# An expert MLP with layer norm and rotation: Gelu rows and the norm's row in PSUM, two engines' lists laid out by quarters of a sequence

**Profile.** One profiled execution on the slowest core, in us unless ns is written; L12 is line 12 of the kernel. 1 busy time (PEld: TensorE's weight loads), 2 busy tenths in 40 slices (PEclk: granted clock), 3 DMA queues, 4 the chain that ended last, 5 costly groups with the idle time before them and its releaser, 6 DMA issues.

```text
span 3021.5 us, 54615 instructions
## 1 busy us (share of the span) xinstructions
PE 2744.7 (91%) x12306; PEld 1220.8 (40%) x12307; DVE 2377.5 (79%) x5177; ACT 887.4 (29%) x1433; POOL 1603.3 (53%) x1619
## 2 busy tenths in 40 slices
PE   2888999889999989998999999999889989999998
PEld 1333444334444434433444444444334433444443
DVE  4688878877778887888877888878887788877777
ACT  4222332223332223322333222222223222233332
POOL 4879727973017974479700478706876479700000
PEclk9899999999999999999999999999999999999999
DMA  4546445655444655546544446545465546534343
GB/s 161 139 115 166 114 132 123 161 129 126 87 101 126 159 132 128 132 111 170 118 108 91 125 114 170 128 105 142 121 153 142 132 105 164 123 87 91 80 94 70
DMA packets 742560, 375.89 MB, mean 124 GB/s; under 512 B 682816, under 2 KB 682944, under 8 KB 733824
## 3 DMA queue, kind: packets, MB, share of 16 engines
q1 hardware_dynamic: 677568, 173.95, 29.9%
q0 software_dynamic: 25984, 130.29, 13.2%
q10 hardware_dynamic: 38976, 71.32, 7.3%
HBM read 174.13 MB, written 33.55 MB: 69 GB/s over the span
## 4 chain that ended last, share of the span: by engine, by line
PE 29%; DVE 29%; DMA 23%; issue 11%; DVEq 6%; ACTq 1%; POOL 1%; ACT 1%; SPq 0%; POOLq 0%
DMA xbuf<-in_x 16%; PE z_ps L825 15%; PE o_ps L841 14%; DVE h L638 7%; DMA hT<-h 5%; DVEq L195 3%; DVE xbuf L671 2%; DVE hid L627 2%; DVE x L632 2%; DVE ln L665 2%; DVE ln L667 2%; DVE xbuf L654 1%; DVE y L686 1%; DVE turned L683 1%; DMA xT<-x 1%
## 5 line engine op out<-in xcount | busy, mean ns | idle before, releaser
L825 PE MATMUL z_ps<-wi,xT 128*128 x6096 | 1449.0, 389 | 173.3 <-DMA xT<-x 119.5
L841 PE MATMUL o_ps<-wo,hT 128*128 x6144 | 1423.8, 382 | 47.7 <-DMA hT<-h 35.0
L825 PEld LDWEIGHTS z_ps<-wi,xT 128*128 128x128 f16 x6096 | 607.8, 100 | 945.7 <-issue 287.9
L841 PEld LDWEIGHTS o_ps<-wo,hT 128*128 128x128 f16 x6144 | 605.0, 98 | 791.0 <-issue 86.2
L471 ACT ACTIVATE hid<-hid 128x512 f32<-128x512 f32 x512 | 322.0, 629 | 1507.4 <-DVE hid L627 1506.2
L638 DVE SCALAR_TENSOR_TENSOR h<-hid,tok,h 128x512 f16<-128x512 f32 x512 | 494.4, 966 | 43.5 <-ACT h L479 31.0
L405 POOL TENSOR_TENSOR wi<-staged 128x512 f32<-128x512 f32 x112 | 133.8, 1195 | 650.1 <-DVE xbuf L648 639.1
L479 ACT ACTIVATE h<-hid,tok 128x512 f16<-128x512 f32 x512 | 369.6, 722 | 281.1 <-DMA hT<-h 262.0
L627 DVE SCALAR_TENSOR_TENSOR hid<-z_ps,tok,bi_all 128x512 f32<-128x512 f32 x512 | 382.2, 747 | 80.1 <-DVE y L686 28.1
L338 POOL TENSOR_SCALAR staged<-staged,wscale 128x512 f32<-128x512 f32 x224 | 197.7, 883 | 20.9
L646 DVE TENSOR_SCALAR ln<-inv,ex 128x1 f32 (+1 forms) x128 | 27.3, 214 | 211.5 <-issue 173.8
(11 more groups left out here) (124 smaller groups left out, 1771.3 us busy)
## 6 DMA issues: line engine op xcount, KB each, us to landing
staged<-in_L_cond_Wi POOLq DMA_DIRECT2D x56, 1024.0 KB, 5.7
staged<-in_L_cond_Wo POOLq DMA_DIRECT2D x56, 1024.0 KB, 6.1
xbuf<-in_x ACTq DMA_DIRECT2D x128, 256.0 KB, 2.7
out<-y ACTq DMA_DIRECT2D x128, 256.0 KB, 2.2
hT<-h SPq DMA_TRANSPOSE x512, 3.1
bi_all<-in_L_cond_bi POOLq DMA_DIRECT2D x7, 1024.0 KB, 7.5
wi<-in_L_cond_Wi SPq DMA_DIRECT2D x4, 1024.0 KB, 8.7
wo<-in_L_cond_Wo ACTq DMA_DIRECT2D x4, 1024.0 KB, 11.7
```

The costliest lines, as they stand in the source:

```text
L825: last = t.matmul(z_ps[:, n, :], xT16[:, j, a, k, :], wi16[:, bass.ds(b, 1), w, k, cs], start=(k == 0 and (a, w) == PASSES[0]), stop=(k == ...
L841: last = t.matmul(o_ps[:, j, :], hT16[:, n, a, c, :], wo16[:, bass.ds(b, 1), w, n * GC + c, :], start=(n == 0 and c == 0 and (a, w) == PAS ...
```

**Timings so far.**

| | us |
|---|---|
| median of 3 runs | 3019.91 (3019.14 to 3029.54) |
| profiled execution | 3023.2 |
| its span, first to last instruction | 3021.5 |
| TensorE busy, granted clock | 2744.7 (91%), 0.97 |
| VectorE busy | 2377.5 (79%) |
| GpSimd busy | 1603.3 (53%) |
| ScalarE busy | 887.4 (29%) |

**Task.**

```
Wi_b, bi_b, Wo_b, bo_b, g_b, be_b = (v[expert_idx] for v in (Wi, bi, Wo, bo, gamma, beta))
h = gelu(einsum('bsh,bhi->bsi', x, Wi_b) + bi_b, approximate=False)      # 512 -> 2048
o = einsum('bsi,bih->bsh', h, Wo_b) + bo_b                               # 2048 -> 512
r = o + x
y = (r - mean(r)) * rsqrt(var(r) + 1e-12) * g_b + be_b
# groups of four features, angles theta and phi of the sequence:
out = [y0*ct + y1*st, -y0*st + y1*ct, y2*cp + y3*sp, -y2*sp + y3*cp]
```

**Modification.**

- `hid` and `turned` go. z stays in its PSUM bank: `z_bank` writes back into `z_ps`, the Gelu works there in place, and the high and low halves read the bank. TensorE may overwrite a bank once the low half is taken (new semaphore `s_free`, raised by an engine NOP behind each low half).
- The residual goes to a PSUM row `r_ps` instead of back into `xbuf`, and the layer norm works on it there. `xbuf` has 5 buffers instead of 6, `h16` four instead of two.
- The root starts from another constant and has 9 steps instead of 11.
- The rotation is shared: ScalarE writes `r_ps` times its cosine to `y` in two operations over pairs of features (`turn_own`), VectorE adds the partner times the sine in four operations over every fourth feature (`rotate`).
- The lists: VectorE scales the next x first, takes its low half behind z0 and the low half of quarter 3 of the sequence before, has the moments in front of z1, the root and the norm in front of z2, and the rotation at the end. ScalarE fetches two ahead behind quarter 1, sums squares at the end, stores y one turn later, and makes its part of the rotation behind quarter 2.
- Scratch of the start, which lay in `hid`, lies in `hT16`.

```diff
-    XB = 6
-    HB = 2
+    XB = 5
...
-        hid = sb("hid", [P, I])
-        h16 = sb("h16", [P, HB, 2, BANK], F16)
+        h16 = sb("h16", [P, NB, 2, BANK], F16)
...
-        turned = sb("turned", [P, H])
-        rot = sb("rot", [P, S, 8])
+        rot = sb("rot", [P, S, 6])
...
-        sq_ps = pb("sq_ps", [P, BANK])
+        r_ps = pb("r_ps", [P, H])
...
             def gelu_bank(s, k, n):
-                hb = hid[:, n * BANK:(n + 1) * BANK]
+                bank = z_ps[:, n, :]
                 act.wait_ge(s_z, s * NB + n + 1)
-                a.activation(hb, hb, ACT.Gelu).then_inc(s_gelu, 1)
+                a.activation(bank, bank, ACT.Gelu).then_inc(s_gelu, 1)
                 act.wait_ge(s_gelu, s * NB + n + 1)
...
-                if n >= HB:
-                    act.wait_ge(s_hT[n - HB], (s + 1) * 16)
-                elif not isinstance(s, int) or s >= 1:
-                    act.wait_ge(s_hT[n - HB + NB], s * 16)
-                a.activation(h16[:, n % HB, 0, :], hb, ACT.Copy, scale=HSCALE[k]).then_inc(s_hhi, 1)
+                if not isinstance(s, int) or s >= 1:
+                    act.wait_ge(s_hT[n], s * 16)
+                a.activation(h16[:, n, 0, :], bank, ACT.Copy, scale=HSCALE[k]).then_inc(s_hhi, 1)
+
+            half = lambda ap, j: ap.rearrange("p (d f) -> p d f", f=4)[:, :, 2 * j:2 * j + 2]
+
+            def turn_own(s):
+
+                for j in range(2):
+                    last = a.activation(half(y[:], j), half(r_ps[:], j), ACT.Copy,
+                                        scale=rot[:, bass.ds(s, 1), j:j + 1].rearrange("p a n -> p (a n)"))
+                last.then_inc(s_turn, 1)
...
+                if there(s, -3, inner):
+                    act.wait_ge(s_y, (s - 2) * 16)
...
-                v.scalar_tensor_tensor(out=hid[:, hb], in0=z_ps[:, n, :], scalar=ZS,
+                v.scalar_tensor_tensor(out=z_ps[:, n, :], in0=z_ps[:, n, :], scalar=ZS,
...
-                hb = slice(n * BANK, (n + 1) * BANK)
                 dve.wait_ge(s_hhi, s * NB + n + 1)
-                v.scalar_tensor_tensor(out=h16[:, n % HB, 1, :], in0=hid[:, hb], scalar=HSCALE[k], in1=h16[:, n % HB, 0, :],
+                v.scalar_tensor_tensor(out=h16[:, n, 1, :], in0=z_ps[:, n, :], scalar=HSCALE[k], in1=h16[:, n, 0, :],
                                        op0=ALU.mult, op1=ALU.subtract).then_inc(s_hlo[n], 1)
+                v.engine_nop().then_inc(s_free, 1)
...
-                xr = row(xbuf, s % XB)
-                v.scalar_tensor_tensor(out=xr, in0=o_ps[:, k, :], scalar=os, in1=xr, op0=ALU.mult, op1=ALU.add).then_inc(s_res, 1)
+                v.scalar_tensor_tensor(out=r_ps[:], in0=o_ps[:, k, :], scalar=os, in1=row(xbuf, s % XB),
+                                       op0=ALU.mult, op1=ALU.add).then_inc(s_res, 1)
...
+            def rotate(s):
+
+
+                every = lambda ap, j: ap.rearrange("p (d f) -> p f d", f=4)[:, j, :]
+                dve.wait_ge(s_turn, s + 1)
+                for to, of, sine in ((0, 1, 2), (1, 0, 3), (2, 3, 4), (3, 2, 5)):
+                    last = v.scalar_tensor_tensor(out=every(y[:], to), in0=every(r_ps[:], of),
+                                                  scalar=row(rot, s, slice(sine, sine + 1)),
+                                                  in1=every(y[:], to), op0=ALU.mult, op1=ALU.add)
+                last.then_inc(s_done, 1)
...
-                pe.wait_ge(s_z, (s - 1) * NB + n + 1)
+                pe.wait_ge(s_free, (s - 1) * NB + n + 1)
```

More of the change, by code:

```diff
@@ L486, in iteration @@
             def iteration(s, k, inner=False):
-                ahead, here = there(s, 1, inner), there(s, 0, inner)
-                if there(s, 2, inner):
-                    fetch_x(s + 2, k)
+                ahead, here, last = there(s, 1, inner), there(s, 0, inner), there(s, -2, inner)
                 if ahead:
-                    sum_x(s + 1, 1 - k)
+                    act.wait_ge(s_xT, (s + 1) * 16)
                 if here:
@@ L495, in iteration @@
                     hi_x(s + 1)
+                if there(s, -3, inner):
+                    store(s - 3)
                 if here:
-                    for n in range(1, NB):
-                        gelu_bank(s, k, n)
-                if there(s, -2, inner):
-                    store(s - 2)
+                    gelu_bank(s, k, 1)
+                if there(s, 2, inner):
+                    fetch_x(s + 2, k)
+                if there(s, -3, inner):
+                    act.wait_ge(s_y, (s - 2) * 16)
+                if here:
+                    gelu_bank(s, k, 2)
+                elif last:
+                    act.wait_ge(s_ln, s - 1)
+                if last:
+                    turn_own(s - 2)
+                if here:
+                    gelu_bank(s, k, 3)
+                if there(s, 2, inner):
+                    sum_x(s + 2, k)
             raws = [w[:, 1].rearrange("p a k n -> p (a k n)").bitcast(F32) for w in (wi16, wo16)]
@@ L543, in _ @@
             pipeline(act, iteration)
+            store(S - 1)
             act.wait_ge(s_y, 16 * S)
@@ new lines, in root @@
+                step(v.tensor_scalar(rstd, rstd, t, None, ALU.mult))
+                step(v.tensor_scalar(t, rstd, rstd, var, ALU.mult, ALU.mult))
+                step(v.tensor_scalar(os, t, 0.375, -1.25, ALU.mult, ALU.add))
+                step(v.tensor_scalar(t, t, os, 1.875, ALU.mult, ALU.add))
+                step(v.tensor_scalar(rstd, rstd, t, None, ALU.mult))
+            def normalise(s, b):
+                step(v.scalar_tensor_tensor(out=r_ps[:], in0=r_ps[:], scalar=mean, in1=row(bgb_all, b, (1, slice(None))),
+                                            op0=ALU.subtract, op1=ALU.mult))
+                v.scalar_tensor_tensor(out=r_ps[:], in0=r_ps[:], scalar=rstd, in1=row(bgb_all, b, (2, slice(None))),
+                                       op0=ALU.mult, op1=ALU.add).then_inc(s_ln, 1)
@@ L701, in iteration @@
                     b, r = slot_value(dve, BUF, s, 1), slot_value(dve, RANK, s, E - 1)
+                if ahead:
+                    scale_x(s + 1)
                 if last:
@@ L707, in iteration @@
                     scale_h(s, k, b)
+                    z_bank(s, 0, b)
+                if back:
+                    lo_group(s - 1, 1 - k, NB - 1)
+                if ahead:
+                    lo_x(s + 1)
                 if last:
@@ L710, in iteration @@
                 if here:
[L711 to L715 removed]
+                    z_bank(s, 1, b)
+                    lo_group(s, k, 0)
                 if last:
@@ L781, in _ @@
             dve.wait_ge(s_tabp, 2)
-            for col, src, sign in ((0, 0, 1), (1, 0, 1), (2, 1, 1), (3, 1, 1), (4, 2, -1), (5, 2, 1), (6, 3, -1), (7, 3, 1)):
+            for col, src, sign in ((0, 0, 1), (1, 1, 1), (2, 2, 1), (3, 2, -1), (4, 3, 1), (5, 3, -1)):
                 step(v.tensor_scalar(rot[:, :, col], o_ps[:, 0, src * S:(src + 1) * S], float(sign), None, ALU.mult))
```

62 lines of the change are left out of this document (17 added, 45 removed).

**Forecast.** VectorE's list was taken to set the turn, stretched beside GpSimd. 21.1 - 2.6 - 0.5 + 1.55 + 1.4 + 0.3 = 21.25 us, times 124, plus 79 x 0.235, start and tail, gave 2825 us, range 2755 to 2895.

**After the run.** The kernel now needs 7.3% less time.

The changed kernel takes 2803.61 us (median of 4 runs, 2799.49 to 2804.59), the kernel before 3022.14 in the same runs: a ratio of 0.9271, 95% interval 0.9251 to 0.9291. The profiled execution took 2803.09 around a span of 2801.4. The forecast was 2825, with a range from 2755 to 2895.

What follows compares the result with a forecast made beforehand.

Steps and rivals of the forecast that it cites:

- The stage that costs, and why: Beside a busy GpSimd, VectorE operations with two SBUF inputs stretch; 79 turns take 24.1 us against 21.1 undisturbed.
- The new rotation: Four VectorE operations of 128 elements, 0.45 us each: +1.55 us a turn, between 1.15 and 2.75.
- The new wait of L652 for ScalarE: VectorE waits for ScalarE's Gelu and high halves before the low half of x: +1.4 us a turn.
- The operands in PSUM: VectorE's inputs moved to PSUM: 0 undisturbed, upper end 0.06 us; disturbed, only L652 stretches, +0.235 in 79 turns.
- The NOPs: Four engine NOPs behind VectorE's low halves: 0.1 us each for three, +0.3 a turn, bounds 0 and 0.2 each.
- The 2.82 of issue is split, not shortened: 0, within 0.4 either way: Head of VectorE's list: moving two of three register loads behind the last rotation operation saves no time.
- VectorE's list still sets the turn: The forecast's main case, chance 0.51: VectorE's list, at 20.8 to 21.7 us, stays the turn's limit.
- The first rival: TensorE sets the pace at 20.65 us a turn, VectorE's list being shorter: 2755 us, chance 0.22.
- GpSimd's preparation: One expert's weights take GpSimd 272.6 us of a 330.4 us stay; at 20.65 a turn about 16 stay spare.
- TensorE's wait for the transpose of x: TensorE's 119.5 us of waiting should go, since the low half of x moves ahead of z1.
- The slow stepped rotation: New rotation operations on VectorE at 0.84 us or more each, so the kernel wins nothing or slows; chance 0.06.
- the rival in which the change does not free VectorE: GpSimd still stretches VectorE's operations with one SBUF input, 3.0 us in 79 turns: 3044 us, chance 0.03.

Runs made afterwards that it cites:

- r_sbuf: The changed kernel with only the norm's row in an SBUF tile in place of PSUM: 2966.23 us, 0.9815 of the kernel before.
- pad5: The changed kernel with five chained one-column operations added at the end of VectorE's list in every turn: 3000.14 us, 0.9916 of the kernel before.
- pad5_free: The changed kernel with five one-column operations at the end of VectorE's list, each to its own cell, unchained: 2827.94 us, 0.9348 of the kernel before.
- pad5_mid: The changed kernel with five chained one-column operations ahead of z3, in the middle of VectorE's list: 2811.17 us, 0.9284 of the kernel before.
- silent: The changed kernel without GpSimd's preparation of experts 1 to 7; all sequences use the first expert's weights: 2767.64 us, 0.9145 of the kernel before.
- compute_only: The changed kernel with GpSimd's arithmetic but only the first two 1 MB weight loads; all sequences use the first expert's weights: 2791.91 us, 0.9224.
- old_rotation: The changed kernel with the four old rotation operations on VectorE alone at its list's end, norm's row in PSUM: 2979.03 us, 0.984 of the kernel before.
- both_sbuf: The changed kernel with the Gelu rows and the norm's row in SBUF in place of PSUM: 3004.17 us, 0.993 of the kernel before.
- gelu_sbuf: The changed kernel with only the Gelu rows in SBUF in place of PSUM: 2868.9 us, 0.9482 of the kernel before.

**Why the prediction was right, and where it was not.**

**The stage that costs, and why: right.** Windows beside a busy GpSimd hold 432 to 462 matmuls where 440 to 460 were named. L657, L691 and L693 stay at 0.74 to 0.76 in both stages, and L652 alone stretches (901 against 752; 0.235 was added, 0.15 to 0.17 measured). The two rows put back into SBUF bring back 201 of 219 us, so without them the rest of the change is worth 18. They are not enough alone: with the rows in PSUM and the old rotation at the list's end, 175 of the 219 are gone again. The gain needs both, a list that GpSimd does not stretch and one that is shorter than TensorE's turn; the old rotation at its old place in the list was not run.

**The terms of VectorE's turn.** The new rotation was forecast at +1.55; from L702 to L625 it takes 1.41, at 455 ns an operation over the kernel (0.45 taken). The new wait of L652 for ScalarE was forecast at 1.4; the timeline shows 1.44, and it recurs in every turn. The operands in PSUM were put at 0 and cost next to nothing: L647 takes 757 ns, L691 759, the moments' L674 699 from PSUM against 695 from SBUF in r_sbuf. The 65 ns an operation worked out from the Trainium skill (VectorE: DVE Perf Modes, the TRN2 errata) do not show. The NOPs were put at +0.3 and cost nothing: L657 ends at 2611.33 and L702 starts at 2611.26, the overlap kept across the NOP.

**The failed step** is "The 2.82 of issue is split, not shortened: 0, within 0.4 either way". Late in the loop of the kernel before, the hole alternates between 2.46 and 2.81 from turn to turn, 2.6 in the mean. After, in the turn shown, only the 1.12 ahead of L666 are left, and L625 starts right behind the rotation: -1.5. That is the undisturbed late turn and not the mean: over the whole kernel 211 us of idle time stood ahead of L646 before (173.8 of issue, 37.6 for TensorE), and 148 ahead of L666 and 66 ahead of L625 stand there after, since in other turns VectorE's room lies there and not at z3. Nor was the hole a fixed part of the list before: from 748 to 895 us, GpSimd all but idle, turns took 20.9 and the idle time ahead of L646, 1.4 to 1.7, ended with TensorE's product. The two loads were moved behind four operations that wait for nothing of their own engine, and the sequencer reads ahead beneath them. pad5, pad5_free and pad5_mid show that it is this, not the work at that place, that decides.

**So what the forecast rested on, "VectorE's list still sets the turn", fell.** The list is 21.25 - 1.5 - 0.3 = 19.45 us, and TensorE sets the undisturbed turn, with 1.5 of waiting at z3. The first rival named this mechanism at a chance of 0.22, with a time of 2755. That time was 49 us too low, for two reasons. Its pace, 20.65, came from the last window of the earlier trace rows; inside the loop the matmuls take 20.9 a turn even with GpSimd silent, and that kernel took 2767.64, 13 above 2755. And GpSimd's work still costs 36 us.

**Why 2825 was near all the same.** The 124 turns from L666 at 108.53 to L666 at 2739.43 took 21.22 us each; the forecast's mean was 21.25 + 79 x 0.235/124 = 21.40. That is 22.6 us; the loop started 3.1 earlier and its tail was 0.9 longer: 2826.3 - 22.6 - 3.1 + 0.9 = 2801.5 of span, against 2801.4. A list that was put 1.8 too long came close to TensorE's pace with GpSimd's remainder, from another cause: that the time came within 22 us was luck.

**The other conditions.** GpSimd's preparation still fits: its idle time ahead of an expert's start at 2191.30 is 57.80 us, as in the second of the earlier trace rows. TensorE's wait for the transpose of x went as forecast; the wait for the transpose of h that was named in its place is smaller, 9.2 us in 6 waits. The slow stepped rotation (0.84 and over) and the rival in which the change does not free VectorE were both wrong: 0.46 and 743 beside GpSimd.

What stays open: how the 24 us of GpSimd's arithmetic reach TensorE now that only L652 stretches. Against `silent`, TensorE in `compute_only` waits 8 us more for its issue, 7.5 more for the transpose of x and 4 more for a bank. VectorE has hardly any wait for TensorE left there, so its list, with the loads exposed again, may set the pace in many turns. No run separated these.

**What to carry to other kernels.**

Count, for every elementwise operation that runs beside GpSimd, how many of its large inputs lie in SBUF; moving one of two to PSUM took the whole stretch away here and cost under 10 ns. Put operations that wait for nothing of their own engine at the end of a loop's turn and chains in its middle: the next turn's register loads then disappear beneath them, as long as those operations need not wait for another engine either. A list's end and its middle do not have the same room: the same 0.92 us cost 196.5 us at the one place and 7.6 at the other.

**What was not expected of the hardware.**

The stretch beside GpSimd is of like size for short and long instructions. Mean times from 200 to 2400 us: 455 to 770 ns for 128 elements (L702 in r_sbuf), 691 to 978 for 512. In old_rotation, the sums of 256 elements with both inputs in SBUF take 708 and 874 ns there, against 432 and 528 from 2500 to 2900, where GpSimd does less. These short ones step over the values in between, so each crosses a whole row; cutting a row into interleaved operations, as the rotation does, multiplies the price.

GpSimd pays as well. Its scaling of a staged piece (the same operation in all), from 200 to 2400 us, first the changed kernel:

```profile
L339 POOL TENSOR_SCALAR staged<-staged,wscale 128x512 f32<-128x512 f32 x210 | 148.2, 706 | 19.6
```

and both_sbuf:

```profile
L340 POOL TENSOR_SCALAR staged<-staged,wscale 128x512 f32<-128x512 f32 x190 | 164.0, 863 | 17.7
```

706 ns against 863 (gelu_sbuf 778, r_sbuf 815): the more of VectorE's operations have two inputs in SBUF, the longer GpSimd's take. Over the kernel GpSimd's busy time fell from 1603.3 to 1369.6 us for the same 1619 instructions.
